# Moving the carried-state products beside the scores, a full-width state product, and a new order of the start, in an eight-core linear-attention and MLP kernel

### What does this kernel compute?

```python
xn = layernorm(x)                                   # x: 8 x 4096 x 1024, f32
q, k = elu(xn Wq^T) + 1, elu(xn Wk^T) + 1           # 8 heads of 64
v, gate = xn Wv^T, sigmoid(xn Wg^T + b)
# per token, per head:
S = g * S + k (x) v ;  z = g * z + k ;  y = (S^T q) / (z.q + eps)
s = (y * gate) Wo^T
h = relu(xn Wfc^T)^2 ;  m = h Wproj^T               # 1024 -> 4096 -> 1024
f = mean of 5 spikes of a leaky neuron driven by m  # five thresholds on m
out = x + s * silu(f)
```

### Which lines change?

- `outs` is split. Its eight products with the carried state `SB` (64-row tiles) become `carried`, issued behind `scores`, which uses 64-row tiles too. The eight 128-row products with `AT` stay where `outs` was. Each bank is now opened once and closed once.
- `state` is four matmuls of 128x128 weights and 130 columns over banks 6 and 7, in place of eight of 128x64 and 65 columns. Half of each result is not used, and `sbd` adds the used blocks in two instructions of 64 partitions.
- GpSimd makes the scaled queries `QG` one chunk ahead.
- Start: 64 transposes of the identity run ahead of the first chunk. Chunks 4 to 7 are normalised on ScalarE, not GpSimd. They are loaded after all of `wv`, and transposed among the gate groups, not ahead of and among the value groups. The four q groups of stage 1 move ahead of chunk 0's recurrence, so each chunk of the first round holds three groups, not four.
- Behind the first MLP layer the first two `pjs` blocks run 28 of their 32 steps each before their last four.

```diff
-        def outs(c):
+        def carried(c):
             for p_ in range(4):
                 for r_ in range(2):
                     q0, q1 = r_ * DKH, (r_ + 1) * DKH
-                    e.matmul(bank[6 + r_][:, p_ * 65:(p_ + 1) * 65],
-                             QG[c % 2][q0:q1, p_ * P:(p_ + 1) * P],
-                             SB[q0:q1, p_ * 65:(p_ + 1) * 65],
-                             start=True, stop=False, tile_position=(q0, 0))
+                    m = e.matmul(bank[6 + r_][:, p_ * 65:(p_ + 1) * 65],
+                                 QG[c % 2][q0:q1, p_ * P:(p_ + 1) * P],
+                                 SB[q0:q1, p_ * 65:(p_ + 1) * 65],
+                                 start=p_ == 0, stop=False, tile_position=(q0, 0))
+            m.then_inc(p_ca, 1)
+
+        def outs(c):
+            for p_ in range(4):
                 for r_ in range(2):
                     h = 2 * p_ + r_
                     m = e.matmul(bank[6 + r_][:, p_ * 65:(p_ + 1) * 65],
                                  AT[c % 2][:, r_ * FH + p_ * P:r_ * FH + (p_ + 1) * P],
-                                 V65[c % 8][:, h * 65:(h + 1) * 65], start=False, stop=True)
+                                 V65[c % 8][:, h * 65:(h + 1) * 65], start=False,
+                                 stop=p_ == 3)
             m.then_inc(p_o, 1)
         def state(c):
             for p_ in range(4):
-                for r_ in range(2):
-                    q0, h = r_ * DKH, 2 * p_ + r_
-                    m = e.matmul(bank[6][q0:q0 + DKH, p_ * 65:(p_ + 1) * 65],
-                                 K2[c % 2][:, h * DKH:(h + 1) * DKH],
-                                 V65[c % 8][:, h * 65:(h + 1) * 65],
-                                 start=True, stop=True, tile_position=(0, q0))
+                lo = p_ % 2 * 130
+                m = e.matmul(bank[6 + p_ // 2][:, lo:lo + 130],
+                             K2[c % 2][:, p_ * P:(p_ + 1) * P],
+                             V65[c % 8][:, p_ * 130:(p_ + 1) * 130], start=True, stop=True)
...
         e.wait_ge(d_cb, 16)
+        for _ in range(64):
+            e.transpose(TB[:, 0:P], identb, identb)
         xt(0)
...
-        xt(4)
         for i in range(4):
             bank_free(gnum(0, "v", i))
             vgroup(0, i)
-            if i == 1:
-                e.wait_ge(v_xr, 5)
-                xt(5)
         for i in range(4):
...
             qkg(0, "g", i)
-            if i % 2 == 1:
-                e.wait_ge(v_xr, 6 + i // 2)
-                xt(6 + i // 2)
+            if i == 0:
+                xt(4)
+            elif i == 1:
+                e.wait_ge(v_xr, 5)
+                xt(5)
+                e.wait_ge(v_xr, 6)
+                for j in range(4):
+                    bank_free(gnum(1, "q", j))
+                    qkg(1, "q", j, 0, 2 * CH)
+        xt(6)
+        e.wait_ge(v_xr, 7)
+        xt(7)
+        e.wait_ge(v_xr, 8)
+        for j in range(4):
+            qkg(1, "q", j, 2 * CH, SW)
...
                 scores(ca)
+                e.wait_ge(g_qg, ca + 1)
+                e.wait_ge(v_sb, 2 * ca + 1)
+                carried(ca)
...
             for n in range(8 * s, 8 * s + 8):
-                if n != 1:
-                    wom(n)
                 if n == 0:
+                    wom(0)
                     wom(1)
-                pjs(n)
+                    pjs(0, 0, 28)
+                    pjs(1, 0, 28)
+                    pjs(0, 28)
+                    pjs(1, 28)
+                elif n > 1:
+                    wom(n)
+                    pjs(n)
...
         def sbd(c):
             e.wait_ge(g_sd, c + 1)
-            e.tensor_tensor(out=SB[:], in0=bank[6][:, 0:260], in1=SD[:], op=ALU.add
-                            )._wait_ge(p_st, c + 1).then_inc(v_sb, 1)
+            for r_ in range(2):
+                q0, q1 = r_ * DKH, (r_ + 1) * DKH
+                new = two[1][q0:q1, :].rearrange("p (b x) -> p b x", b=2)[
+                    :, :, 0:260].rearrange("p b (j x) -> p b j x", x=130)[
+                    :, :, :, r_ * 65:(r_ + 1) * 65]
+                e.tensor_tensor(out=quads(SB[q0:q1, :]), in0=new, in1=quads(SD[q0:q1, :]),
+                                op=ALU.add)._wait_ge(p_st, c + 1).then_inc(v_sb, 1)
...
+        vcopy(0, 3)
+        xnorm0(4)
         gate(0, 0)
+        xnorm0(5)
         gate(0, 1)
+        xnorm0(6)
         gate(0, 2)
+        xnorm0(7)
         gate(0, 3)
+        for i in range(4):
+            phi(1, "q", i)
...
-        e.wait_ge(d_wt["wk"][0], 16)
-        xload(4)
-        xload(5)
         xstore(0)
-        e.wait_ge(d_wt["wv"][0], 16)
-        xload(6)
-        xload(7)
+        e.wait_ge(d_wt["wv"][1], 16)
+        for c in range(4, 8):
+            xload(c)
```

More of the change, by code:

```diff
@@ L154, in build_program @@
     d_out = [sem(f"d_out{i}") for i in range(3)]
-    p_xt, p_kt, p_sc, p_g, p_o, p_st, p_yt, p_lg = [
-        sem("p_" + n) for n in ("xt", "kt", "sc", "g", "o", "st", "yt", "lg")]
+    p_xt, p_kt, p_sc, p_ca, p_g, p_o, p_st, p_yt, p_lg = [
+        sem("p_" + n) for n in ("xt", "kt", "sc", "ca", "g", "o", "st", "yt", "lg")]
     v_bn, v_xr, v_k2, v_at, v_qf, v_kf, v_dn, v_rc, v_yn, v_sb, v_yb, v_su, v_nl = [
@@ L162, in build_program @@
         sem("a_" + n) for n in ("xn0", "sum", "sq", "rl", "ex", "v", "th", "su", "tb")]
-    g_mean, g_var, g_rstd, g_nmr, g_xn, g_qg, g_sd, g_su = [
-        sem("g_" + n) for n in ("mean", "var", "rstd", "nmr", "xn", "qg", "sd", "su")]
+    g_ve, g_rs, g_nm, g_mean, g_var, g_rstd, g_xn, g_qg, g_sd, g_su = [
+        sem("g_" + n) for n in ("ve", "rs", "nm", "mean", "var", "rstd", "xn", "qg", "sd", "su")]
     p_fc, p_pj, p_wo = [sem("p_" + n) for n in ("fc", "pj", "wo")]
@@ L180, in build_program @@
     KINDS = "qkvg"
-    def gnum(s, kind, i):
[L184 to L189, removed]
+    NE = 20
+    GORDER = ([(0, kind, i) for kind in KINDS for i in range(4)]
+              + [(1, "q", i) for i in range(4)]
+              + [(1, kind, i) for i in range(4) for kind in "kvg"]
+              + [(s, kind, i) for s in range(2, NS) for i in range(4) for kind in KINDS])
+    GNUM = {key: n for n, key in enumerate(GORDER)}
+    PORDER = [key for key in GORDER if key[1] in "qk"]
+    PNUM = {key: n for n, key in enumerate(PORDER)}
+    def gnum(s, kind, i):
+        return GNUM[s, kind, i]
     def gbank(g):
-        return (0, 1, 2, 4, 5, 6, 7)[g % 7] if g < 16 else (g - 16) % 3
+        return (0, 1, 2, 4, 5, 6, 7)[g % 7] if g < NE else (g - NE) % 3
     def gprev(g):
@@ L202, in evac @@
     def evac(g):
-        s, kind, i = gkind(g)
+        s, kind, i = GORDER[g]
         return {"q": v_qf, "k": v_kf, "v": a_v, "g": a_th}[kind], 4 * s + i + 1
     def pnum(s, kind, i):
-        k = KINDS.index(kind)
-        return 8 * s + (4 * k + i if s == 0 else 2 * i + k)
+        return PNUM[s, kind, i]
     def pdone(n):
-        s, o = n // 8, n % 8
-        kind, i = (KINDS[o // 4], o % 4) if s == 0 else (KINDS[o % 2], o // 2)
+        s, kind, i = PORDER[n]
         return {"q": v_qf, "k": v_kf}[kind], 4 * s + i + 1
     def xn_ready(c):
-        return (a_xn0, c + 1) if c < 4 else (g_xn, c - 3)
+        return (a_xn0, c + 1) if c < 8 else (g_xn, c - 7)
     def fbank(f):
@@ L326, in fcs, with pjs @@
             m.then_inc(p_fc, 1)
-        def pjs(n):
+        def pjs(n, lo=0, hi=NFT):
             s, t, d = n // 8, n % 8 // 2, n % 2
[L331 to L337, removed]
+            if lo == 0:
+                if n >= 3:
+                    e.wait_ge(v_ac, 5 * (n - 3) + 5)
+                elif n == 0:
+                    e.wait_ge(v_yb, NCH)
+                else:
+                    e.wait_ge(v_at, NCH)
+            for ft in range(lo, hi):
                 if n % 8 == 0 and ft in (0, 16):
@@ L345, in pjs @@
                              start=ft == 0, stop=ft == NFT - 1)
-            m.then_inc(p_pj, 1)
+            if hi == NFT:
+                m.then_inc(p_pj, 1)
         def wom(n):
@@ L352, in wom @@
                 e.wait_ge(d_wt["wo"][1], 16)
-                e.wait_ge(v_sb, NCH + 1)
+                e.wait_ge(v_sb, 2 * NCH + 1)
             if n % 8 == 0:
@@ L375, in pe_program @@
             qkg(0, "q", i, 0, 2 * CH)
+            if i == 1:
+                xt(2)
             if i == 2:
-                xt(2)
-        e.wait_ge(v_xr, 3)
-        xt(3)
+                e.wait_ge(v_xr, 3)
+                xt(3)
         e.wait_ge(v_xr, 4)
@@ L409, in pe_program, with group, nextx @@
                 ca, cx = 4 * (s - 1) + i, 4 * (s + 1) + i
[L410 to L416, removed]
+                def group(kind):
+                    if s < NS:
+                        bank_free(gnum(s, kind, i))
+                        if kind == "v":
+                            vgroup(s, i)
+                        else:
+                            qkg(s, kind, i)
+                    else:
+                        fcs(4 * i + KINDS.index(kind))
+                def nextx():
+                    if cx < NCH:
```

(137 more changed lines are left out.)

### Where does the old version spend its time?

How to read it: one execution, slowest core, us unless ns; L and a number is a source line. 1 busy time by engine, 2 the same in 40 slices (tenths; PEclk the granted TensorE clock), 3 DMA queues, 4 the chain that set the end, 5 groups by cost and what they waited for, 6 DMA issues and landing times.

```text
span 1298.2 us, 18656 instructions; the slowest of 8 cores (1290.6 to 1298.2 us)
## 1 busy us (share of the span) xinstructions
PE 1262.6 (97%) x6946; PEld 594.8 (46%) x6946; DVE 684.1 (53%) x1066; ACT 374.8 (29%) x638; POOL 233.0 (18%) x296
## 2 busy tenths in 40 slices
PE   5799999999999999999999999999999999999996
PEld 3355555554444444444444444444444444444443
DVE  3465565565653653565365446535543664464365
ACT  4565565553321023003201310230132023103200
POOL 3644444431310110010011001001100110010011
PEclk9899999999999999999999999999999999999998
DMA  9878777702675220221122012202201220121011
GB/s 178 204 142 154 148 159 153 144 21 79 98 137 106 67 64 2 66 66 49 33 62 69 17 49 66 65 9 74 77 21 34 67 64 17 66 65 49 1 52 55
DMA packets 40891, 98.87 MB, mean 76 GB/s; under 512 B 4321, under 2 KB 12642, under 8 KB 38754
## 3 DMA queue, kind: packets, MB, share of 16 engines
q1 hardware_dynamic: 34320, 75.64, 20.1%
q0 software_dynamic: 6336, 22.02, 12.5%
q10 hardware_dynamic: 146, 0.00, 0.0%
HBM read 90.31 MB, written 29.36 MB: 92 GB/s over the span
## 4 chain that ended last, share of the span: by engine, by line
PE 94%; DMA 3%; POOL 1%; DVE 1%; issue 0%; ACT 0%; SPq 0%; DVEq 0%; POOLq 0%
PE pb L324 34%; PE pb L342 34%; PE pb L246 11%; PE pb L360 4%; PE pb L259 4%; DMA XB<-x_tok 2%; PE pb L290 2%; PE pb L284 1%; PE pb L233 1%; DMA wv_sb<-wv 1%; PE pb L274 1%; PE pb L308 1%; DMA pj_sb<-pj 1%; PE pb L300 1%; POOL XN L827 1%; PE pb L266 1%
## 5 line engine op out<-in xcount | busy, mean ns | idle before, releaser
L342 PE MATMUL pb<-pj_sb,HF 128*128 128x512 bf16 x2048 | 454.2, 380 | 2.5 <-DMA pj_sb<-pj 2.5
L324 PE MATMUL pb<-XRF,fc_sb 128*128 128x512 bf16 x1792 | 387.9, 379 | 0.0
L342 PEld LDWEIGHTS pb<-pj_sb,HF 128*128 128x128 bf16 x2048 | 200.7, 98 | 245.6 <-issue 5.1
L672 DVE TENSOR_TENSOR HF<-RL,pb 128x512 bf16<-128x512 bf16 x256 | 176.0, 688 | 231.3 <-ACT RL L529 231.3
L324 PEld LDWEIGHTS pb<-XRF,fc_sb 128*128 128x128 bf16 x1792 | 175.3, 98 | 211.4
L529 ACT ACTIVATE RL<-pb 128x512 bf16<-128x512 f32 x256 | 153.0, 598 | 325.4 <-PE pb L324 311.7
L934 POOL TENSOR_TENSOR OT<-OT,XO 128x512 f32<-128x512 f32 x63 | 79.6, 1264 | 806.6 <-DVE OT L702 806.6
L687 DVE SCALAR_TENSOR_TENSOR AC<-pb,AC 128x512 bf16<-128x512 f32 x256 | 176.8, 690 | 7.8
L534 ACT ACTIVATE TG<-AC 128x512 bf16<-128x512 bf16 x64 | 40.3, 630 | 439.6 <-DVE AC L687 439.6
L683 DVE TENSOR_SCALAR AC<-pb 128x512 bf16<-128x512 f32 x64 | 44.3, 692 | 162.3 <-PE pb L342 162.3
L360 PE MATMUL pb<-wo_sb,YBF 128*128 128x512 bf16 x256 | 65.5, 379 | 0.0
(11 more groups left out here) (87 smaller groups left out, 925.1 us busy)
## 6 DMA issues: line engine op xcount, KB each, us to landing
XB<-x_tok SPq DMA_DIRECT2D x32, 512.0 KB, 5.6
XO<-x_tok SPq DMA_DIRECT2D x64, 256.0 KB, 3.6
out<-OT SPq DMA_DIRECT2D x64, 256.0 KB, 3.4
fc_sb<-fc POOLq DMA_DIRECT2D x16, 512.0 KB, 8.1
pj_sb<-pj POOLq DMA_DIRECT2D x16, 512.0 KB, 12.1
XRF<-xr_s SPq DMA_DIRECT2D x7, 1024.0 KB, 5.2
xr_s<-XRB SPq DMA_DIRECT2D x4, 1024.0 KB, 8.5
xr_s<-XRA SPq DMA_DIRECT2D x4, 1024.0 KB, 7.1
```

Of the source, the lines that this page charges most:

```text
L324: m = e.matmul(fbank(f), fc[:, (ft * 8 + dk) * P:(ft * 8 + dk + 1) * P], xr[:, dk * SW:(dk + 1) * SW], start=dk == 0, stop=dk == 7)
L342: m = e.matmul(bank[3 + n % 3], HF[:, ft * SW + t * CH:ft * SW + (t + 1) * CH], pj[:, ft * D + d * FH:ft * D + (d + 1) * FH], start=ft == ...
L672: e.tensor_tensor(out=HF[:, ft * SW:(ft + 1) * SW], in0=RL[f % 2][:], in1=fbank(f), op=ALU.mult)._wait_ge(a_rf, f + 1).then_inc(v_h, 1)
```

### How fast was the old version?

| what | us |
|---|---|
| median of 3 runs (lowest) | 1298.48 (1297.47) |
| profiled execution: time; span of its slowest core | 1299.81; 1298.2 |
| TensorE (PE) busy | 1262.6 (97%) |
| VectorE (DVE) / ScalarE (ACT) / GpSimd (POOL) busy | 684.1 / 374.8 / 233.0 |
| TensorE busy in 0-20, 20-40, 40-60 | 5.78, 14.40, 17.80 |
| share of the DMA engines in the same stretches | 0.92, 1.03, 0.75 |
| granted clock of TensorE in the same stretches | 1.00, 0.97, 0.86 |
| first matmul; first group of stage 1 starts at | 12.41; 61.84 |
| VectorE busy in 145-170, of 25.00 | 14.58 |

### Did it help?

Faster: a run takes 1.5% less time than it did.

The changed kernel took 1279.05 us, median of 4 runs (1278.67 to 1279.79), against 1298.48 before: a ratio of 0.9854, with an interval of 0.9834 to 0.9873. It is 19.4 us faster, 1.5%, where 36 us were forecast, and lies 2 us outside the range. All medians here are of fast runs; the few slow ones, in which the cores of one die show a lower granted clock and which took up to 1434.52 us, are left out.

A forecast was written before the change was run, and what follows sets the result against it. From 62 us on TensorE, without gaps, was taken to bound the kernel, and at the start the loads. Savings of 24 + 9 + 2.5, about 36 us, gave 1262 us, with a range of 1250 to 1277.

The forecast's parts named there:

- Splitting the mixed block and the full-width state: Recurrence chunks on TensorE: fewer changes of tile shape save 0.75 us in each of 32 chunks, about 24 us.
- The start gains 9 us: Start: the 7.1 us wait for GpSimd's normalisation goes, some matmuls clock higher, four q groups fill idle time; 9 us.
- The wait of 2.5 us for the last projection weights: First projection blocks: another block's work goes in front of this wait for the last weight pieces, so 2.5 us should vanish.
- The strongest way to no gain: Recurrence block: weight loads of 97 ns, not shape changes, hold the small matmuls; 18 us lost against 11 won, 1305 us.
- VectorE stays well short of full: Recurrence chunks: VectorE gains one short instruction in each chunk and stays well short of full.

### Why was the prediction wrong?

The main cause: the change is a gain of about 31 us in the recurrence block (the split of the mixed small matmuls and the full-width state) and two losses of about 6 us each, late input loads at the start and an order of the first projection blocks that makes TensorE wait for VectorE. The kernel before with the recurrence block alone took 1266.23 us against 1297.07. The whole change took 1279.05. With the four loads put back in their old places it took 1272.83, with the old projection order 1272.42, with both 1269.02.

1. *Splitting the mixed block and the full-width state save 0.75 us for each of 32 chunks, 24 us.* Right in mechanism, too small in size. Its own terms, 1.13 for the mixed block, 0.25 and at least 0.25 for its two halves, and 0.1 for the state, give 0.73 at the most. The chunk fell from 9.81 to 8.85 us, 0.96, and the block alone saves 30.8 us. The parts read from TensorE's timeline are: the products with the masked scores 0.26 us where the mixed block took 1.13 (-0.87), scores and carried products 0.46 where the scores took 0.33 (+0.13), and the projection groups ahead of the state and of the products 1.73 where they took 1.82 (-0.18). The prediction counted one of these two changes, at about 0.1, and allowed the eight products up to 0.45. That a change of tile shape costs time is shown: with the products with the carried state, still as one group, moved away from the scores, which adds two changes to a chunk, the kernel took 1284.08 us, 5.0 more, and the two changes appear in the timeline as 0.1 us each. That the old block paid for nothing else is an estimate: with the longer group ahead of it, it took 1.13 + 0.09 us, the same matmuls in two groups take 0.13 + 0.26, and the 0.83 between them is 0.10 for each of its eight changes of shape, the price that the moved group shows. This leaves next to nothing for the other difference, that each bank was opened and closed four times, but no run tested that by itself. The Trainium skill names such a cost without a price ("TensorEngine Tiling (Array Packing)", Key Properties: changing the tiling mode, and not just the tile, drains the engine); the trace agrees in that each change costs 0.1 us.

2. *The start gains 9 us: the wait for GpSimd's normalisation goes, and four q groups fill idle time.* Wrong, and this is the step that failed first. The wait for GpSimd went, and its place was taken by one for the input. The change loads chunks 4 to 7 only when all of `wv` has landed, so chunk 4's statistics start at 48.03 us, where before they started at 34.27, and TensorE stands 7.30 us in front of its transposes on the slowest core (3.3 to 6.1 on the others), with three gate groups behind them in program order. I read from the diff that the loads moved and reasoned only about chunk 7, which "still comes at about 50 us". What mattered was chunk 4, the first that TensorE asks for. The four q groups did fill a gap, but the first scores now wait 3.3 us for the last of them on its way through ScalarE and VectorE; with them back in their old place the kernel took 1277.21 us, so they bring nothing clear of the noise. At the end of the chunks the changed kernel stands at 347.13 us (median of cores), the kernel with the recurrence block alone at 339.79: the new start costs 7.3 us more than the old one, where 9 less were forecast. Putting the loads back gives 6.2 of that.

3. *The wait of 2.5 us for the last projection weights vanishes.* It did, and a wait of 5.1 us for VectorE came in, on every core. Letting two blocks end together leaves VectorE with both to finish at once, and the third output-projection block needs the bank that the first one still holds. The stretch from the end of the chunks to the fourth output-projection block took 57.57 us in place of 52.07 (medians of cores): three of the eight cores had had no wait there to lose, and the rest 0.7 to 2.9. With the old projection order it took 52.78. I priced what the new order took away and did not ask what is released by the end of a block.

4. *The strongest way to no gain, small matmuls held by weight loads of 97 ns.* It did not happen: eight products with 128x128 weights follow each other in 0.26 us, 33 ns each, though a weight load has a busy time of 97 ns.

5. *VectorE stays well short of full.* Right: the second instruction for the state lengthens its work on the state from 0.43 to 0.88 us a chunk. It was busy for 71.1 of the 98.1 us from 145 us on, where before it was 58.9, and on the slowest core TensorE never waits for it between 85 and 370 us.

In sum, 24 + 9 + 2.5 were forecast. Read at the end of the chunks and at the fourth output-projection block, in medians of cores, the block gave 32.1 us, the new start took 7.3 and the projection order 5.5: 19.3 in all, and 19.4 by the device time.

### What carries over to other kernels?

Small matmuls of different tile shapes belong in groups, each next to work of its own shape; here grouping and moving them took a tenth off each chunk. When loads are put in another order, look at the first tile that the in-order engine asks for, not at the last one, and ask what stands behind it in program order. When two blocks are interleaved to hide a wait, ask who takes over when a block ends and which buffer that frees: here hiding 2.5 us of DMA cost 5.1 us of VectorE.

### What did the runs show of the hardware?

The 64 transposes ahead of the first chunk left TensorE fast for a short time only. On the slowest core they ran from 3.76 to 9.43 us, TensorE then stood for 3.97 us, and the first chunk's eight transposes took 0.61 us where they had taken 1.01 before the change. After another wait of 1.75 us the second chunk's took 1.01, and the granted clock was 0.50, the 1.2 GHz level, from 15.76 to 21.11. On cores 0, 2 and 5 the second chunk's were fast too (0.61), on core 3 neither. On the slowest core the fourth chunk was transposed at 22.90 us, before the change at 23.34, though the statistics of the first began 1 us later (8.93 and 7.95). A run without the transposes was not made, so what they cost or gain stays open.

A gap costs more than its length. After the wait of 5.1 us the granted clock was 0.50, the 1.2 GHz level, from 397.70 to 400.00, and four output-projection matmuls took 1.66 us where they took 0.86 without a wait ahead of them. From the end of the chunks to the fourth output-projection block the changed kernel took 57.57 us in the median with this wait, and 51.0 to 51.2 on two cores of the kernel before that had no wait there: 6.4 to 6.6 us for a wait of 5.1. After the wait of 7.3 us the granted clock was 0.50 too, and eight transposes were busy for 1.01 us, where 0.61 is usual.
